# A post-norm transformer stack on one core: the feed-forward norm's mean taken out by TensorE with a centring matrix, its squares summed by ScalarE

### What is the reference?

```python
def ffn_layer(x, g, bln, W1, b1, W2, b2):
    mu = x.mean(-1, keepdims=True)
    var = ((x - mu) ** 2).mean(-1, keepdims=True)
    xn = (x - mu) / jnp.sqrt(var + 1e-05) * g + bln
    hg = xn @ W1 + b1
    a, gate = jnp.split(hg, 2, -1)
    return a * jax.nn.gelu(gate, approximate=False) @ W2 + b2

for i in range(DEPTH):                                   # DEPTH = 6
    x = attn_layer(shift_tokens(x), Wqkv[i], ...) + x
    x = ffn_layer(shift_tokens(x), ln_g[i], ln_b[i], W1[i], b1[i], W2[i], b2[i]) + x
```

### Which lines change?

The four transposes of the ln slot become four fp32 products with `center`, the identity less 1/128 everywhere, so that what lands in PSUM is transposed and has its mean taken out. ScalarE squares the four tiles in the ln slot, each with the sum of its row put out beside it; the squares themselves go to `xn` and are overwritten. GpSimd turns the sums into variance plus epsilon, then into the power -1/2; its product with the mean is gone. The normalising activation has a scale and no bias any more. VectorE's `norm_stats` (four bn_stats, four bn_aggr, two small tensor_scalar) is removed.

```diff
@@ -852,10 +852,10 @@
         ss_max = early.place("ss_max", [128, H])
         den = early.place("den", [128, H])
         rden = early.place("rden_l", [128, 2, H])
-        stats = early.place("stats", [128, NT, 6])
-        mv = early.place("mv", [128, NT, 2])
+        center = early.place("center", [128, D])
+        dev = early.place("square_sums", [128, NT])
+        var = early.place("variance", [128, NT])
         rstd = early.place("rstd", [128, NT])
-        nmr = early.place("nmr", [128, NT])
         stats_c, mv_c = early.place("stats_c", [128, B * NT, 6]), early.place("mv_c", [128, B * NT, 2])
         rstd_c = early.place("rstd_c", [128, B * NT])
         PT = early.place("PT", [128, H, 2, W])
@@ -881,10 +881,8 @@
         tab_made, cos_done, sin_done, sum_done, rot_done = (sem(n) for n in ("tab_made", "cos_done", "sin_done", "rope_summed", "rot_done"))
         s_full, max_done, sub_done, exp_done = sem("scores_done"), sem("max_done"), sem("sub_done"), sem("exp_done")
         den_done, rden_done, norm_done, pt_done = sem("den_done"), sem("rden_done"), sem("p_normalised"), sem("pt_done")
-        st_done, mv_done, var_done, rstd_done = sem("stats_done"), sem("mv_done"), sem("var_done"), sem("rstd_done")
+        dev_done, var_done, rstd_done = sem("square_sums_done"), sem("var_done"), sem("rstd_done")
         seeded, xw_moved = sem("scores_seeded"), [sem(f"earlier_inputs_moved{k}") for k in range(2)]
-        neg_done, nmr_done = sem("mean_negated"), sem("nmr_done")
-
         m0_taken = sem("first_values_taken")
         l_full, l_free, c_full, c_sum = sem("last_ln_full"), sem("last_ln_free"), sem("c_transposed"), sem("c_summed")
         c_stats, c_mv, c_var, c_rstd, c_norm, c_out = (sem(n) for n in (
@@ -1038,6 +1036,7 @@
                 nc.gpsimd.memset(kT[:, :, 0:W], 0.0).then_inc(s_init, 1)
                 nc.gpsimd.memset(xw[:], 0.0).then_inc(s_init, 1)
                 nc.gpsimd.memset(xs2[:], 0.0).then_inc(s_init, 1)
+                nc.gpsimd.tensor_scalar(center[:], keep.ident[:], 1.0, -1.0 / D, ALU.mult, ALU.add).then_inc(s_init, 1)
 
             def tables(layer, t):
 
@@ -1084,11 +1083,12 @@
                                         ALU.mult).then_inc(norm_done, 1)
 
             def rstd_of(it):
+                pool.wait_ge(dev_done, it + 1)
+                nc.gpsimd.tensor_scalar(var[:], dev[:], 1.0 / D, EPS, ALU.mult, ALU.add).then_inc(var_done, 1)
                 pool.wait_ge(var_done, it + 1)
-                nc.gpsimd.tensor_tensor(rstd[:], mv[:, :, 1], keep.half[:, 0:NT], ALU.pow).then_inc(rstd_done, 1)
-                pool.wait_ge(rstd_done, it + 1)
-                pool.wait_ge(neg_done, it + 1)
-                nc.gpsimd.tensor_tensor(nmr[:], mv[:, :, 0], rstd[:], ALU.mult).then_inc(nmr_done, 1)
+                if it:
+                    pool.wait_ge(f_free, fi["ln", it - 1] + 1)
+                nc.gpsimd.tensor_tensor(rstd[:], var[:], keep.half[:, 0:NT], ALU.pow).then_inc(rstd_done, 1)
 
             def last_rstd(i):
                 _, tiles = FINAL[i]
@@ -1248,7 +1248,7 @@
                     ps = bank_f("ln", it)
                     pe.wait_ge(xs2_moved, 32 * (it + 1))
                 for t in range(NT):
-                    last = nc.tensor.transpose(ps[:, 128 * t:128 * t + 128], xs2[:, 128 * t:128 * t + 128], ident[:])
+                    last = nc.tensor.matmul(ps[:, 128 * t:128 * t + 128], xs2[:, 128 * t:128 * t + 128], center[:], start=True, stop=True)
                 last.then_inc(l_full if it == LAST else f_full, 1)
 
             def ffn_norm(it):
@@ -1322,7 +1322,7 @@
 
             def slot(T):
                 if T == 0:
-                    pe.wait_ge(s_init, 4)
+                    pe.wait_ge(s_init, 5)
                     pe.wait_ge(s_initv, 3)
                 if is_tile(T):
                     scores(T)
@@ -1451,13 +1451,24 @@
                 q0 = 128 * t + W * w
                 nc.scalar.copy(zT[:, :, q0:q0 + W], full_g("z", T, w)[:].rearrange("p (h q) -> p h q", h=H)).then_inc(g_free, 1)
 
+            def square_sums(it):
+                final = it == NIT - 1
+                ps = keep.ps_2[:, 1, :] if final else ps_f
+                act.wait_ge(*((l_full, 1) if final else (f_full, fi["ln", it] + 1)))
+                if it:
+                    act.wait_ge(g_full, gi["xn", it - 1] + 1)
+                    act.wait_ge(var_done, it)
+                for t in range(NT):
+                    last = nc.scalar.activation(xn[:, t, :], ps[:, 128 * t:128 * t + 128], ACT.Square, accum_out=dev[:, t:t + 1])
+                last.then_inc(dev_done, 1)
+
             def norm(it):
                 final = it == NIT - 1
                 ps = keep.ps_2[:, 1, :] if final else ps_f
-                act.wait_ge(nmr_done, it + 1)
+                act.wait_ge(dev_done, it + 1)
+                act.wait_ge(rstd_done, it + 1)
                 for t in range(NT):
-                    last = nc.scalar.activation(xn[:, t, :], ps[:, 128 * t:128 * t + 128], ACT.Identity,
-                                                bias=nmr[:, t:t + 1], scale=rstd[:, t:t + 1])
+                    last = nc.scalar.activation(xn[:, t, :], ps[:, 128 * t:128 * t + 128], ACT.Identity, scale=rstd[:, t:t + 1])
                 last.then_inc(l_free if final else f_free, 1)
 
             def take_xnT(it):
@@ -1490,6 +1501,8 @@
                     for k in range(3):
                         gate(gates, k)
                     act.preload_act_table_set(LN_EXP)
+                if ffn_at("ln", T) is not None:
+                    square_sums(ffn_at("ln", T))
                 if next_values(T):
                     take_value_weights(*next_values(T))
                 if is_tile(T + 3):
@@ -1518,6 +1531,7 @@
                 shift_last(1)
                 for k in range(3):
                     gate(SECOND, k)
+                square_sums(LAST)
                 norm(LAST)
                 take_xnT(LAST)
                 for k in range(3):
@@ -1612,21 +1626,6 @@
                 dve.wait_ge(o_full, oi["attn", it, half] + 1)
                 base = (it % B) * S + 256 * half
                 nc.vector.tensor_tensor(x[:, base:base + 256], ps_o[:, 0:256], x[:, base:base + 256], ALU.add).then_inc(o_free, 1)
-
-            def norm_stats(it):
-                if it == NIT - 1:
-                    dve.wait_ge(l_full, 1)
-                    ps = keep.ps_2[:, 1, :]
-                else:
-                    ps = full_f("ln", it)
-                for t in range(NT):
-                    nc.vector.bn_stats(stats[:, t, :], ps[:, 128 * t:128 * t + 128]).then_inc(st_done, 1)
-                dve.wait_ge(st_done, NT * (it + 1))
-                for t in range(NT):
-                    nc.vector.bn_aggr(mv[:, t, :], stats[:, t, :]).then_inc(mv_done, 1)
-                dve.wait_ge(mv_done, NT * (it + 1))
-                nc.vector.tensor_scalar(mv[:, :, 1], mv[:, :, 1], EPS, None, ALU.add).then_inc(var_done, 1)
-                nc.vector.tensor_scalar(mv[:, :, 0], mv[:, :, 0], -1.0, None, ALU.mult).then_inc(neg_done, 1)
 
             def full_o(*name):
                 dve.wait_ge(o_full, oi[name] + 1)
@@ -1686,8 +1685,6 @@
                     sums(T)
                 if ffn_at("out", T) is not None:
                     ffn_residual(ffn_at("out", T))
-                if ffn_at("ln", T) is not None:
-                    norm_stats(ffn_at("ln", T))
                 if T + 2 >= 1 and is_tile(T + 2):
                     times_norms(T + 2)
                 if values is not None:
@@ -1708,7 +1705,6 @@
                 last_normalise(0)
                 residual(LAST, 1)
                 last_sum(1)
-                norm_stats(LAST)
                 last_normalise(1)
                 for k in range(3):
                     hidden(SECOND, k)
```

### Where does the old version spend its time?

The page is one execution under the profiler, slowest core; times in us unless marked ns, Lnnn a source line. Parts: engine busy times, 40 slices in busy tenths (PEclk is TensorE's granted clock), DMA queues, the critical chain, the costliest instruction groups (busy, mean ns, idle before and its releaser), DMA issues.

```text
span 1861.3 us, 48906 instructions
## 1 busy us (share of the span) xinstructions
PE 1739.0 (93%) x19904; PEld 1001.3 (54%) x19904; DVE 1708.5 (92%) x1780; ACT 1321.3 (71%) x2362; POOL 1202.1 (65%) x893
## 2 busy tenths in 40 slices
PE   8999997788999999999999999999999999999987
PEld 3233322455656566566565665665665656555654
DVE  6788977999999999999999999999999999999974
ACT  0465664767788778777887787777877887788753
POOL 3011115869697767877777877778776787777741
PEclk8699999899999999999999999999999999999998
DMA  5121111000101010110011010101100110001000
GB/s 165 50 63 54 55 36 37 10 7 17 44 16 41 16 26 13 47 41 16 11 28 47 19 36 16 28 22 39 41 16 9 32 47 16 9 18 28 13 13 23
DMA packets 61558, 58.86 MB, mean 32 GB/s; under 512 B 12912, under 2 KB 52016, under 8 KB 61344
## 3 DMA queue, kind: packets, MB, share of 16 engines
q1 hardware_dynamic: 61344, 55.83, 10.5%
HBM read 32.80 MB, written 4.39 MB: 20 GB/s over the span
## 4 chain that ended last, share of the span: by engine, by line
PE 52%; DVE 34%; issue 8%; ACT 3%; POOL 1%; DMA 1%; SPq 0%; DVEq 0%; POOLq 0%; ACTq 0%
PE ps_o L1237 8%; PE ps_g L1181 8%; PE ps_g L1225 7%; DVE rot L1609 6%; DVE ss L1587 6%; PE ps_s L1212 5%; DVE rcos L1595 4%; PE ps_g L1269 4%; DVE ss_max L1561 3%; PE ps_s L372 3%; PE ps_g L1190 3%; PE ps_f L1283 3%; DVE PT L1577 3%; DVE den L1569 3%; PE ps_g L367 3%
## 5 line engine op out<-in xcount | busy, mean ns | idle before, releaser
L1059 POOL TENSOR_TENSOR rsin<-qk,scaled_tab 128x1024 f32<-128x1024 f32 x192 | 457.6, 2405 | 19.4 <-PE ps_s L372 14.8
L1181 PE MATMUL ps_g<-wqk,xs 128*128 128x512 f32 x768 | 404.0, 609 | 14.5 <-ACT qk L1405 10.3
L1237 PE MATMUL ps_o<-zT,M 128*128 128x256 f32 x1504 | 343.7, 382 | 0.0
L1452 ACT COPY zT<-ps_g 128x512 f32<-128x512 f32 x384 | 196.5, 598 | 200.7 <-PE ps_g L1225 200.7
L1237 PEld LDWEIGHTS ps_o<-zT,M 128*128 128x128 f32 x1504 | 285.5, 191 | 69.8 <-issue 33.6
L1190 PEld LDWEIGHTS ps_g<-ident,rot 128*128 128x128 f32 x1536 | 190.4, 141 | 230.6 <-issue 147.4
L1083 POOL TENSOR_TENSOR Pl<-Pl,rden_l 128x1024 f32<-128x1024 f32 x96 | 184.5, 1922 | 174.3 <-DVE rcos L1602 150.9
L1405 ACT COPY qk<-ps_g 128x512 f32<-128x512 f32 x376 | 223.3, 594 | 65.8 <-PE ps_g L1181 54.2
L1190 PE MATMUL ps_g<-ident,rot 128*128 128x128 f32 x1536 | 231.6, 274 | 26.1 <-ACT xnT L1465 25.0
L1602 DVE TENSOR_TENSOR rcos<-rcos,rsin 128x2048 f32<-128x2048 f32 x96 | 221.8, 2310 | 12.3 <-POOL rsin L1059 2.2
L1595 DVE TENSOR_TENSOR rcos<-qk,scaled_tab 128x2048 f32<-128x2048 f32 x96 | 223.6, 2329 | 9.7
(11 more groups left out here) (165 smaller groups left out, 2750.8 us busy)
## 6 DMA issues: line engine op xcount, KB each, us to landing
wqk<-in_wqk SPq DMA_DIRECT2D x24, 256.0 KB, 4.3
xs<-xF SPq DMA_DIRECT2D x168, 32.0 KB, 1.9
Q<-q_parts SPq DMA_DIRECT2D x48, 96.0 KB
K<-k_parts SPq DMA_DIRECT2D x48, 96.0 KB
xw<-xw SPq DMA_DIRECT2D x96, 48.0 KB, 1.9
wvT<-in_wvT SPq DMA_DIRECT2D x6, 512.0 KB, 4.4
wo<-in_wo SPq DMA_DIRECT2D x6, 512.0 KB, 5.1
scaled_tab<-in_tab SPq DMA_DIRECT2D x24, 128.0 KB
```

Source lines behind the costliest of these rows:

```text
L1059: nc.gpsimd.tensor_tensor(r4[:, :, :, e, :], n4[:, :, :, 1 - e, :], sin[:, :, :, e, :].broadcast_to([128, 2, H, DH // 2]), ALU.mult).then_ ...
L1181: nc.tensor.matmul(bank_g("qk", T, j)[:], xs[:, it % 2, W + 128 * t:W + 128 * t + 128], wqk[:, S * j:S * j + S], start=True, stop=True).th ...
L1237: last = nc.tensor.matmul(ps_o[:, 0:256], M[(it // B) % 2][:, h, :], zT[:, h, 256 * half:256 * half + 256], start=h == 0, stop=h == H - 1)
L1452: nc.scalar.copy(zT[:, :, q0:q0 + W], full_g("z", T, w)[:].rearrange("p (h q) -> p h q", h=H)).then_inc(g_free, 1)
```

### How fast was the old version?

| | |
|---|---|
| time, median of 3 | 1860.5 us (1857.14 to 1869.35) |
| profiled execution | 1863.86 us, span in the trace 1861.3 us, mean granted TensorE clock 0.969 |
| busy: TensorE matmul / weight load | 1739.0 us (93%) / 1001.3 us (54%) |
| busy: VectorE | 1708.5 us (92%) |
| busy: ScalarE | 1321.3 us (71%) |
| busy: GpSimd | 1202.1 us (65%) |
| chain that ended last | TensorE 52%, VectorE 34%, issue 8%, ScalarE 3%, GpSimd 1%, DMA 1% |

### What was expected?

TensorE and VectorE, both almost full, were to share the bound. Of VectorE's 37 us relief, 0.5 us an iteration over 24, or 12 us, was to come through: 1848 us, range 1832 to 1863.

### What happened to the run time?

The edit saved 1.6% of the run time.

The changed kernel takes 1831.89 us (median of 4, 1829.85 to 1833.15) beside 1858.82 us before (1855.82 to 1869.35): ratio 0.9844, interval 0.9803 to 0.9885. The profiled execution took 1833.0 us, its span is 1831.2 us against 1861.3.

What follows compares the result with a forecast made beforehand.

Steps and rivals of the forecast that it cites:

- the bound: Steady part: TensorE and VectorE both almost full, handing the bound to each other inside one iteration of about 62 us.
- the size of the relief: VectorE's statistics and two small operations leave the ln slot: 1.5 us a norm, 37 us over 24, or 2%.
- how much is cut off: Of VectorE's 37 us, waits on ScalarE's chain and TensorE let through 0.5 us an iteration, 12 us.
- the two idle times: ScalarE's idle wait for VectorE's subtraction ahead of the exponential: 0.77 us, or 1.29 us where it waits longer.
- TensorE's four extra passes: Start of ScalarE's chain: eight TensorE passes instead of four, about 0.44 us more at 0.11 us a pass.
- a little more: Where ScalarE waits for GpSimd's bias product, removing that product can add a little gain; no size given.
- The way to the other side: Slow squares or GpSimd steps delay z copies and normalising about 1 us: 0.7 us an iteration, near 1877 us; slower chance 0.10.
- the 1.6 us expected: Four squares on ScalarE take about 1.6 us, fitting into but nearly filling its idle 2.05 us before the z copies.

### Why was the prediction partly right and missed the size?

**Main cause.** The change is faster because VectorE, which set the pace of nearly the whole iteration (in the 21 iterations of the steady part it waited for 21 of 1310.6 us), is relieved of 1.5 us a norm. With the ten statistics instructions alone put back on VectorE (reading x in SBUF), and all the rest of the change kept, the kernel took 1861.08 us, as slow as before (ratio 1.0012); with them alone removed from the kernel before, so that GpSimd need not wait for them either, it took 1832.48 us against 1831.89 us for the whole change.

**Right: the bound and the size of the relief.** The prediction gave VectorE 1.5 us a norm, 37 us in all, and expected it to come through only in part. The ln slot on VectorE went from 15.57 to 14.24 us on average, and 27 us of the 37 arrived in the time.

**Wrong: how much is cut off.** The prediction let only 0.5 us an iteration through, 12 us. ScalarE's chain (z copies, normalising, four copies) stood 0.77 us behind VectorE's subtraction, or 1.29 us in other iterations; only that much of the relief could come through, and TensorE's 0.44 us for its extra passes was to be taken off it, which left 0.3 us and 0.9 us. An iteration became 1.19 us shorter (62.41 to 61.22). The cut is there as it said, but smaller. The iterations with the 0.77 us are those that also make the next layer's value weights, here called even, the others odd. Where nothing else disturbs a slot, the ln slot shrank by 1.48 us (15.57 to 14.09, in 15 of 21 iterations); even iterations kept 1.14 us of it (the gate slot grew from 14.98 to 15.32 us) and odd ones all of it. The step that failed is what was taken off the two idle times, and what was added for the lighter chain:

- TensorE's four extra passes were charged in full, 0.44 us an iteration or 10.6 us, and that is the larger part of the miss. With plain transposes back in the changed kernel 5.7 us came off; in undisturbed slots odd iterations stay as they are (14.98 us) and even ones go from 15.32 to 15.23 us. Part of the passes falls into waits: the value weights' products, which waited 0.30 us for ScalarE before, wait no more.
- In even iterations the 0.77 us was right: with a ready bias put back into the normalising, which brings the old length of ScalarE's chain back, the gate slot is 15.69 us, so 0.77 us of the 1.48 come through, passes and all. The shorter normalising (386 ns a tile in place of 475) was counted as nothing and gives another 0.37 us there, down to the 15.32 us at which TensorE's own stream sets the slot. On the time of the whole kernel it can't be told from noise: 1833.04 us with that bias.
- In odd iterations the chain itself moved. ScalarE had waited 1.03 us ahead of the normalising for GpSimd, and GpSimd for VectorE's statistics; now the normalising, where undisturbed, starts 0.6 us earlier and is shorter. So the 1.48 us came through whole, 0.19 us more than the idle 1.29 us. The prediction had this as "a little more", tied to the product that goes; the wait ends with the product still there as well, once the statistics are gone.
- GpSimd's product with the mean: the change swaps it for a variance step (1.68 us), so that two steps still stand between the sums and the normalising. With the product and the bias back as a third step the kernel took 1846.49 us, 14.6 us more: one step more would have cost half of the gain.
- The clock was left out. Before, TensorE waited about 1.5 us for xnT in every other iteration, and in four of 21 gate slots its clock then fell: the six gate products took 4.51 us instead of 2.81 and the slot 16.7 us instead of 14.98. Those four slots alone are 6.8 us (4 times 1.7). In the changed kernel the longest such wait is 0.98 us and no gate slot of the 21 shows it. The row of the wait was in view; what it did to the products behind it was not looked at.

Added up over the 21 iterations of the steady part: the undisturbed slots give 27.7 us (eleven times 1.48, ten times 1.14), the clock 6.8 us, and 9.6 us are lost again to longer slots, 2.6 of them to ln slots of 14.5 us in six iterations; their cause is open; 24.9 us are left. So the measured gain is the relief less a smaller cut than forecast, and a quarter of it is clock.

**The way to the other side** was slow squares or slow steps on GpSimd. The steps are slow (1.68 and 3.17 us for 128 x 4 elements), and a third one costs 14.6 us; the two that the change has just fit. The four squares with their sums last 1.2 us in the timeline, under the 1.6 us expected, and fit ahead of the z copies, where ScalarE still waits 0.80 to 1.12 us.

**Open.** VectorE's own work would allow 60.4 us an iteration (the sum of the undisturbed slots, 14.98, 15.86, 15.44 and 14.10); the changed kernel takes 61.22. The kernel before without the statistics, and the same without GpSimd's product and the bias too, both end at 1832 us, while the changed kernel with plain transposes ends at 1826.15 us, though it has the squares and a variance step to do. The first two show waits of 1.5 to 1.8 us for xnT and one or two slow gate slots each, the last no wait over 1.04 us and no slow slot. Over the 21 iterations the profiled executions differ by 4.6 and 3.3 us, of which the slow gate slots are 1.7 and 3.4 us. That the clock makes up this difference is argued from the traces, does not cover the first, and was not isolated.

### What carries over to other kernels?

Where two engines are over 90% busy, measure the stage's length on one of them from marker to marker: it shows at once whether the engine that is relieved sets it. When an engine waits twice in one slot, ask whether the change removes the first wait too: then part of it adds to the slack of the second, as 0.6 of the 1.03 us did here. Do not take a second engine's added work off the gain before you have seen whether it has waits to fall into, and count the dependent steps on GpSimd between two busy engines: a third one of 1.42 us cost 0.6 us an iteration. And look at what follows a wait of TensorE: behind some of the waits of 1.5 us here the fallen clock cost 1.7 us more.

### What did the runs show of the hardware?

- TensorE's granted clock fell after one wait of 1.5 us, with TensorE 96% busy over the 21 iterations (0.66 on average over 5 us around the gate products, between its two levels of 1.2 and 2.4 GHz), in some of the cases only: of the eleven waits of 1.5 us or more before, four are followed by a gate slot of 16.7 us; of the waits of about 1 us none is. With the statistics back on VectorE, eleven gate slots have a wait of 2.33 us and seven of them were slow. The Trainium skill, "TensorE: Matmul & The Clock Gate", "What's actually happening", states that the throttled clock is the default and that activity releases it. The trace agrees with the release: each of the four times the granted clock was back at 2.4 GHz while TensorE worked on. Which level is the default no run here shows.
- GpSimd's power of 128 x 4 elements takes 3.07 us (3.17 in the changed kernel) beside VectorE's 2.3 us products of two SBUF tensors, and the product behind it 1.52 us. At the end of the program the power takes 1.03 us beside a stream transpose on VectorE, which reads one SBUF tensor, and the product 0.20 us with VectorE all but idle. GpSimd's timeline before, once in the steady part and once at the end (start us, us):

```profile
1074.38 3.07 POOL L1088 TENSOR_TENSOR rstd<-mv,minus_half 128x4 f32<-128x4 f32 x1 [1.79 <-DVE mv L1628]
1077.53 1.52 POOL L1091 TENSOR_TENSOR nmr<-mv,rstd 128x4 f32<-128x4 f32 x1
```

```profile
1814.97 1.03 POOL L1088 TENSOR_TENSOR rstd<-mv,minus_half 128x4 f32<-128x4 f32 x1
1816.08 0.20 POOL L1091 TENSOR_TENSOR nmr<-mv,rstd 128x4 f32<-128x4 f32 x1
```

The Trainium skill, "GPSIMD Engine Reference", "1. Specifications", states that its SBUF interfaces are shared with VectorE, with contention from instructions that have two SBUF inputs; the trace agrees.
- An activation without a per-partition bias is 89 ns shorter (386 against 475 ns). The Trainium skill, "ScalarE: Activation LUTs", "What ACT_TABLE_LOAD costs", gives about 93 ns for each such operand; the trace agrees.
